# A decoder layer in split fp32: the first cross-attention Q projected inside the last self-attention tile

### What does this kernel compute?

```python
# x, ctx: 16 x 64 x 512 fp32 (1024 tokens); S = 64
def self_attn(x):                                  # 32 heads of 16
    q, k, v = split(clip(x @ Wqkv.T, -8, 8), 3)
    q, k = layernorm(q) * q_w + q_b, layernorm(k) * k_w + k_b
    scores = q @ k.T / 4 + alibi                   # causal
    return softmax(scores) @ v @ Wout.T
def cross_attn(x, ctx):                            # 8 groups, 4 query heads each, of 128
    Q, K, V = x @ Wq.T, ctx @ Wk.T, ctx @ Wv.T
    return softmax(causal(Q @ K.T / 128**0.5)) @ V @ Wd.T
def ffn(x):                                        # 8 experts, mean over the 2 highest gates
    return mean(top2(relu(x @ W_e + b_e), x @ W_gate + b_gate))
x = layernorm(x + self_attn(x))
x = layernorm(x + cross_attn(x, ctx))
x = layernorm(x + ffn(x))
```

### What was edited?

The four Q projections of group 0, first half, move from the head of cross-attention into the last self-attention step; their outputs, split, are kept in the upper half of `xt`'s columns. `WV` is split first and used in step 6, `WK` in step 7. Tile statistics are taken one tile a step, tiles 0 to 3 are normalised by the end of step 5 (their root on GpSimd), tiles 4 to 6 in the last step, tile 7 at the head of cross-attention. K of the second half is projected before the first cross-attention step, V of it in two parts within. At the start GpSimd's weight splits wait for tile 0's norm, and VectorE clips V of tile 0 and splits its Q before it normalises tile 1.

```diff
-        WK, CTX0, WV, CTX1, WQ = range(0, 1), range(1, 5), range(5, 6), range(6, 10), range(10, 14)
-        BY_DVE = CTX0[1:]
-        EARLY = range(NT - 2)
+        WV, CTX0, WK, WQ, CTX1 = range(0, 1), range(1, 5), range(5, 6), range(6, 10), range(10, 14)
+        BY_DVE = CTX0[1:2]
+        EARLY, MIDDLE = range(TH), range(TH, NT - 1)
# TensorE, self-attention
+            def project_q0(h):
+                wait_later(pe, WQ[h])
+                pe.wait_ge(nt.lo, TH)
+                pe.wait_ge(*((top["k_lo"], 1), (y_added, NT - 1), (q_lo, 1), (q_lo, 2))[h])
+                for c in range(C):
+                    last = products(nc, R[1 - h % 2][:, :], [a[:, h, c * DK:(c + 1) * DK] for a in wq0],
+                                    [a[:, c, 0:HALF] for a in top["xt"]], start=(c == 0), stop=(c == C - 1))
+                last.then_inc(q_done, 1)
             def step(i):                       # step 6, between turn_probs(i, 1) and weigh(i, 0)
-                elif one:
-                    pe.wait_ge(y_added, NT - 2)
-                    wait_later(pe, WK[0])
-                    project_kv(0)
+                else:
+                    pe.wait_ge(v_clipped, NT)
+                    project_kv(1)
+            def last_step(i):
+                scores(i)
+                turn_att(i - 1)
+                pe.wait_ge(nt.lo, 1)
+                project_kv(0)
+                pe.wait_ge(masked, 4 * i + 2)
+                nt.turn(pe, EARLY[2:], BANKS)
+                project_out(i - 1)
+                turn_probs(i, 0, False)
+                turn_probs(i, 1, False)
+                project_q0(0)
+                weigh(i, 0)
+                turn_probs(i, 2, False)
+                weigh(i, 1)
+                turn_probs(i, 3, False)
+                project_q0(1)
+                weigh(i, 2)
+                weigh(i, 3)
+                project_q0(2)
+                turn_att(i)
+                project_q0(3)
+                project_out(i)
# VectorE, self-attention
+            def last_step(i):                  # ... mask, row_max_of, att_lo, split_lo, sums, probs_lo
+                q0_lo(0)
+                x_stat(i - 1)
+                probs_lo(i, 2)
+                probs_lo(i, 3)
+                gather(i, 0)
+                q0_lo(1)
+                gather(i, 1)
+                chain = Chain(dve, x_step, 2)
+                x_aggregate(MIDDLE, chain)
+                cols = slice(MIDDLE[0], MIDDLE[-1] + 1)
+                rsqrt(nc, chain, nt.mv[:, cols, 1], nt.rstd[:, cols], nt.tmp[:, cols])
+                nt.shift(MIDDLE)
+                q0_lo(2)
+                att_lo(i)
+                q0_lo(3)
+                add_out(i)
             clip_qk(1, 1)
+            clip_v(0)
+            spread_q0()
             first(1, chain0)
             weights_lo((12, 14))
-            clip_v(0)
# GpSimd, self-attention
             def step(i):
+                if i == TH + 1:
+                    invert_x()
...
             split_x(1)
-            weights_lo((9, 11, 13, 15))
+            pool.wait_ge(qk_normed, 1)
+            weights_lo((9, 11))
             pool.wait_ge(par_in, 32)
             split_k(0)
             spread_k(0)
-            pool.wait_ge(zeroed, 2)
-            spread_q(0)
             split_x(2)
+            weights_lo((13, 15))
# TensorE, cross-attention
             turn_v(0)
-            project_q(0, 0, 0)
-            nt.turn(pe, LATE, BANKS)
-            scores(0, (0, 1))
-            scores(0, (2, 3))
+            scores(0, range(TH))
+            nt.turn(pe, LATE[0:2], LATE_BANKS)
+            turn_scores(0)
+            nt.turn(pe, LATE[2:], LATE_BANKS)
+            project_k(1, 0, 1)
             pe.wait_ge(nt.lo, NT)
-            turn_scores(0)
-            step(0, 0, 0)
+            step(0, 0, 0, first=True)
```

More of the change, by code:

```diff
@@ L121, in self_attention @@
         tmp2 = sb("tmp2", [P, 2])
-        halves = sb("halves", [P, 3, 2])
+        tmp_x = sb("tmp_x", [P, TH])
+        halves = sb("halves", [P, 3, TH])
         shift_qk = sb("shift_qk", [P, 2])
@@ L133, in self_attention @@
         FIRST = [(R[0][:, :], R[1][:, :], SC[:, 2, :]), (SC[:, 0, :], SC[:, 1, :], R[0][:, :])]
-        BANKS = [R[0], R[1], SC[:, 0, :], SC[:, 1, :], R[0], T[1]]
+        BANKS = [R[1], R[0], SC[:, 0, :], SC[:, 1, :]]
+        q0 = [a[:, :, HALF:].rearrange("p t (b h s) -> p t b h s", b=2, h=HG) for a in top["xt"]]
+        wq0 = [a[:, 2 * C:3 * C, :] for a in top["big"]]
+        q_done, q_hi, q_lo = top["q_done"], top["q_hi"], top["q_lo"]
         raw_in = [sem(f"raw_in{i}") for i in range(SLOTS)]
@@ L335, in project_out, with project_kv @@
                 elif i == NT - 2:
-                    pe.wait_ge(top["k_lo"], 1)
+                    pe.wait_ge(nt.lo, 2)
                 else:
-                    pe.wait_ge(nt.lo, 2)
+                    pe.wait_ge(q_lo, 3)
                 for c in range(C):
-                    last = products(nc, R[1][:, :], [a[:, c, :] for a in ot], [a[:, c, :] for a in wout],
+                    last = products(nc, R[i != NT - 2][:, :], [a[:, c, :] for a in ot], [a[:, c, :] for a in wout],
                                     start=(c == 0), stop=(c == C - 1))
                 last.then_inc(y_done, 1)
[L344 to L348, removed]
-                                    [a[:, 2 * c, :] for a in wqkv], start=(c == 0), stop=(c == C - 1))
-                if C - 1 in cs:
-                    last.then_inc(top[("k_done", "v_done")[j]], 1)
+            def project_kv(j):
+                wait_later(pe, (WK, WV)[j][0])
+                for c in range(C):
+                    wait_later(pe, CTX0[c])
+                    last = products(nc, R[1 - j][:, :], [a[:, j, c * DK:(c + 1) * DK] for a in wkv],
+                                    [a[:, 2 * c, :] for a in wqkv], start=(c == 0), stop=(c == C - 1))
+                last.then_inc(top[("k_done", "v_done")[j]], 1)
+            def project_q0(h):
+                wait_later(pe, WQ[h])
+                pe.wait_ge(nt.lo, TH)
+                pe.wait_ge(*((top["k_lo"], 1), (y_added, NT - 1), (q_lo, 1), (q_lo, 2))[h])
+                for c in range(C):
+                    last = products(nc, R[1 - h % 2][:, :], [a[:, h, c * DK:(c + 1) * DK] for a in wq0],
+                                    [a[:, c, 0:HALF] for a in top["xt"]], start=(c == 0), stop=(c == C - 1))
+                last.then_inc(q_done, 1)
             def step(i):
-                one, two = i + 1 < NT, i + 2 < NT
+                two = i + 2 < NT
                 scores(i)
@@ L357, in step @@
                     turn_att(i - 1)
-                if one:
-                    turn_k(i + 1)
+                turn_k(i + 1)
                 if two:
@@ L366, in step @@
                     project(i + 2, 0, R[0][:, :])
-                elif one:
+                else:
                     pe.wait_ge(v_clipped, NT - 1)
                     project(NT - 1, 2, R[0][:, :])
-                if one:
-                    turn_q(i + 1)
+                turn_q(i + 1)
                 if i > 0:
                     project_out(i - 1)
-                turn_probs(i, 0, one)
-                turn_probs(i, 1, one)
+                turn_probs(i, 0, True)
+                turn_probs(i, 1, True)
                 if two:
@@ L378, in step @@
                     project(i + 2, 1, R[1][:, :])
-                elif one:
-                    pe.wait_ge(y_added, NT - 2)
-                    wait_later(pe, WK[0])
-                    project_kv(0)
+                else:
+                    pe.wait_ge(v_clipped, NT)
+                    project_kv(1)
                 weigh(i, 0)
-                turn_probs(i, 2, one)
+                turn_probs(i, 2, True)
                 weigh(i, 1)
-                turn_probs(i, 3, one)
+                turn_probs(i, 3, True)
                 if two:
@@ L389, in step @@
                     project(i + 1, 2, R[0][:, :], range(0, 2))
[L390 to L393, removed]
-                else:
+                else:
+                    pe.wait_ge(y_added, NT - 2)
+                    nt.turn(pe, EARLY[0:1], BANKS)
                     pe.wait_ge(top["vt_out"], 1)
-                    pe.wait_ge(y_added, NT - 1)
-                    nt.turn(pe, EARLY[0:2], BANKS)
+                    nt.turn(pe, EARLY[1:2], BANKS)
                 weigh(i, 2)
@@ L416, in _ @@
                 pe.wait_ge(w_lo[m], NU // 2)
-            for i in range(NT):
+            for i in range(NT - 1):
                 step(i)
[L419 to L424, removed]
+            last_step(NT - 1)
         @block.scalar
@@ L510, in later, with q0_hi @@
                     nc.scalar.activation(later_unit(0, m), raw[:, m % SLOTS, :], ACT.Copy).then_inc(later_hi, 1)
+            def q0_hi(h):
+                act.wait_ge(q_done, h + 1)
+                nc.scalar.activation(q0[0][:, :, :, h, :],
+                                     R[1 - h % 2][:, :].rearrange("p (t b s) -> p t b s", b=2, s=S),
```

(198 more changed lines are left out.)

17 lines of the change are left out of this document (6 added, 11 removed).

### Where does the old version spend its time?

How to read it: one execution, slowest core, us unless ns; L and a number is a source line. 1 busy time by engine, 2 the same in 40 slices (tenths; PEclk the granted TensorE clock), 3 DMA queues, 4 the chain that set the end, 5 groups by cost and what they waited for, 6 DMA issues and landing times. The chain is left out here.

```text
span 998.1 us, 14438 instructions
## 1 busy us (share of the span) xinstructions
PE 937.4 (94%) x5184; PEld 764.0 (77%) x5184; DVE 540.7 (54%) x917; ACT 430.0 (43%) x788; POOL 361.5 (36%) x343
## 2 busy tenths in 40 slices
PE   6599999867999999999999999999999799999994
PEld 4478888655788888888888888888888668888883
DVE  6888888864444344433434444343444746555546
ACT  5566667552443534533543434345234314334323
POOL 5687777631340243223313402412330402222312
PEclk9799999978999999999999999999999799999998
DMA  9311110201120120111101101201102041111002
GB/s 326 117 33 32 33 33 23 85 22 55 43 64 1 43 64 11 54 40 42 42 21 42 57 6 42 63 0 42 53 0 85 1 171 43 43 42 42 0 0 84
DMA packets 25544, 49.91 MB, mean 50 GB/s; under 512 B 3488, under 2 KB 3488, under 8 KB 25120
## 3 DMA queue, kind: packets, MB, share of 16 engines
q1 hardware_dynamic: 25504, 49.39, 16.1%
HBM read 43.09 MB, written 2.10 MB: 45 GB/s over the span
## 5 line engine op out<-in xcount | busy, mean ns | idle before, releaser
L1308 DVE TENSOR_TENSOR q_lo<-cR,q_hi 128x512 fp32r<-128x512 f32 x64 | 44.3, 692 | 134.0 <-ACT q_hi L1215 134.0
L1432 POOL TENSOR_TENSOR c_probs<-c_probs,c_mx 128x1024 f32<-128x1024 f32 x16 | 30.5, 1903 | 225.9 <-DVE c_mx L1347 225.9
L59 PE MATMUL cR<-wd_hi,c_ot_lo 128*128 128x512 f32 x256 | 102.2, 399 | 0.0
L59 PE MATMUL eF<-big_hi,x_cols_lo 128*128 128x512 f32 x256 | 100.0, 391 | 1.1 <-PEq L963 1.1
L61 PE MATMUL cR<-wd_hi,c_ot_hi 128*128 128x512 f32 x256 | 100.6, 393 | 0.0
L59 PE MATMUL cR<-x_cols_hi,big_lo 128*128 128x512 f32 x256 | 100.2, 391 | 0.0
L60 PE MATMUL cR<-wd_lo,c_ot_hi 128*128 128x512 f32 x256 | 100.1, 391 | 0.0
L61 PE MATMUL cR<-x_cols_hi,big_hi 128*128 128x512 f32 x256 | 100.1, 391 | 0.0
L61 PE MATMUL eF<-big_hi,x_cols_hi 128*128 128x512 f32 x256 | 99.7, 390 | 0.0
L60 PE MATMUL eF<-big_lo,x_cols_hi 128*128 128x512 f32 x256 | 99.7, 390 | 0.0
L60 PE MATMUL cR<-x_cols_lo,big_hi 128*128 128x512 f32 x256 | 99.7, 389 | 0.0
(11 more groups left out here) (238 smaller groups left out, 2312.0 us busy)
## 6 DMA issues: line engine op xcount, KB each, us to landing
raw<-in_w_q SPq DMA_DIRECT2D x32, 256.0 KB, 2.9
raw<-in_w_d SPq DMA_DIRECT2D x32, 256.0 KB, 2.9
raw<-in_w_e SPq DMA_DIRECT2D x8, 1024.0 KB, 5.4
raw<-in_w_kv SPq DMA_DIRECT2D x16, 256.0 KB, 2.8
v_st<-v_st SPq DMA_DIRECT2D x32, 128.0 KB, 2.3
raw<-in_w_qkv SPq DMA_DIRECT2D x12, 256.0 KB, 4.8
x_tok<-in_x_rows SPq DMA_DIRECT2D x1, 2048.0 KB, 11.1
raw<-in_ctx_cols SPq DMA_DIRECT2D x8, 256.0 KB, 4.6
```

What stands on the lines that cost most here:

```text
L59: nc.tensor.matmul(out, ll, rh, start=start, stop=False)
L1308: return nc.vector.tensor_tensor(dst, src, hi.bitcast(F32), ALU.subtract).then_inc(done, 1)
L1432: nc.gpsimd.tensor_tensor(v2, v2, mx[:].unsqueeze(2).broadcast_to([P, 4 * TH, S]), ALU.subtract).then_inc(shifted, 1)
```

### How fast was the old version?

| | before |
|---|---|
| median of 3 runs (lowest to highest) | 1000.58 us (999.81 to 1002.31) |
| the profiled execution, its span | 1000.31 us, 998.1 us |
| busy: PE, PEld | 937.4 us (94%), 764.0 us (77%) |
| busy: DVE, ACT, POOL | 540.7 us (54%), 430.0 us (43%), 361.5 us (36%) |
| mean granted TensorE clock | 0.971 |

### What did the forecast say?

TensorE, busy 94% of the span, was taken to set the end, with gains only in its waits and low clock. 1000.6 - 22 (passage) - 1.5 (start) + 0.5 (middle tiles) = 977.6 us; predicted 977.5, 971.5 to 985.5 in 8 of 10 cases.

### What happened to the run time?

Change in run time: -2.2%.

| | before | after |
|---|---|---|
| median (lowest to highest) | 1001.32 us (999.81 to 1002.31, 4 runs) | 979.31 us (978.59 to 979.86, 4 runs) |
| ratio, 95% interval | | 0.9781 (0.9764 to 0.9798) |
| the profiled execution, its span | 1000.31 us, 998.1 us | 978.76 us, 976.9 us |
| mean granted TensorE clock | 0.971 | 0.982 |

The account below looks back on a forecast made before the run.

Parts of the forecast that it names:

- the passage between the two attentions: Self- to cross-attention, 175 to 190 and 200 to 240 us: 22 of TensorE's 27 us lost to waits and low clock return.
- the start: Before step 0, where TensorE waits 10.67 us: freeing VectorE's first root from GpSimd's interference gains 1.5 us.
- the middle tiles: Middle tiles of self-attention: extra statistics and a root on GpSimd may cost 0.5 us.
- VectorE's queue: Last self-attention tile: VectorE has some 27 us of work in about 30 us, so some TensorE waits stay.
- The V projection without the wait for the residual sum: Passage between the attentions: this projection now waits only for V's clip and the split inputs; no separate size given.
- The strongest way to slower: Last tile: projections wait on VectorE's longer queue, clock stays low, 68 instead of 59 us, total 1009 us; slower 0.03.
- the first root on VectorE: Start: freed of GpSimd's slowing, about 2 us; the second root is still overlapped and the step waits for all weights.

### Why was the prediction right?

977.5 us was forecast, 979.3 us measured. That it came out so close is partly luck: against its terms the passage between the two attentions gave 1.7 us more than forecast, and the start, the middle tiles and a stretch without a term together 3.3 us less.

The main cause is independent work in TensorE's waits at the passage from self-attention to cross-attention. The forecast said that the K projection and the four Q projections would fill waits and half-clock stretches worth 27 us there, that 22 of them would come back, and that no matmul would be saved. That is what happened: between the scores of step 6 and the second step of cross-attention TensorE now needs 96.96 us instead of 120.69 us for the same matmuls, 23.7 us less. Of that, 15.4 us are TensorE's standstill, which fell from 19.5 to 4.0 us, and 8.3 us are the low clock: the same matmuls kept TensorE busy for 101.2 us at a granted clock of 0.89 before, and for 92.9 us at 1.00 now. The largest share is Q's place: with only the four Q projections put back behind the last tile the kernel took 990.6 us, 11.3 us more, with a granted clock of 0.80 and then 0.50 in the last tile. VectorE's queue there was sized well: forecast as 27 us of work in 30 us, it was 25.4 us in 31.0 us.

The forecast lumped everything that acts there into one sum. The runs divide it. The later weights split sooner are a cause of their own, which the forecast did not price: with the Q projections put back and seven of these splits moved behind the last tile's probabilities besides, the time rose to 996.1 us, since GpSimd scaled the last tile's attention only after 8.61 us of splits and TensorE waited 7.4 us for it. The V projection without the wait for the residual sum, which the forecast named, is worth 3.5 us together with VectorE's new queue: with the wait and the old queue back the kernel took 982.8 us. By its trace the dear part is not the sum but the three splits ahead of it, which took VectorE 4.71 us beside GpSimd where the one in the new order takes 0.72 us; the wait and the queue were not tried apart.

The strongest way to slower, VectorE's longer queue keeping the clock low through the last tile, did not come: in the profiled execution the granted clock stayed at 1.00 there, with no wait above 0.3 us inside the tile.

The step that missed is the term "may cost 0.5 us" for the statistics and the root in the middle tiles: it measured 1.95 us, four times as much, in the step that works on tile 5 (23.85 instead of 21.90 us). In four other kernels with the same step it was 1.3 to 3.2 us, the most where the clock fell in it. The root of tiles 0 to 3 is fifteen small operations on GpSimd, ahead of the shift of tile 5's scores (the subtraction of the row maxima). The last of them starts at 152.73 us, and the shift, which started at 151.31 us before, starts at 152.88 us with a kernel that was 0.8 us ahead. TensorE, which had no listed wait in this step before, then waits 0.82 and 0.95 us. With twelve of the fifteen operations left out, the step was 1.44 us shorter and the kernel took 976.9 us. The rest goes with the statistics on VectorE, ahead of the masking of the scores.

The start was also over-sized, 1.5 us against 0.9 us in the two traces, and even that is not firm, since the first scores start at 35.56 to 36.60 us in five kernels with the new start and at 36.69 and 36.91 us in two with the old one. The forecast's reason held for the first root on VectorE, whose two-element operations all take about 0.17 us now; but the first step waits for the weights split behind the second root, and Q's split was moved onto VectorE, where it took 3.52 us next to GpSimd instead of 1.40 us on GpSimd. With the old start put back the median was the same 979.3 us, so the runs do not show that the start helps at the end.

Last, 1.3 us of the lead go at the passage to the experts, where the code is unchanged and the forecast had no term. The change is not shown to cause them: with the same code and nearly the same waits this stretch took from 39.84 to 41.94 us in seven traces, by how long TensorE ran at the low clock in it.

On the slow VectorE operations the Trainium skill, page "SBUF — State Buffer", section "Who interferes with whom", says that a VectorE instruction with two SBUF inputs contends with a GpSimd instruction that reads SBUF, and that one waits until the other is through. The traces agree: with VectorE's old queue back, the second and the third weight split ended 0.54 us after the GpSimd operation beside them, and GpSimd's subtraction behind the first split took 2.33 us instead of 1.91 us. At the start of the kernel before, a two-element operation of VectorE's second root that took 1.82 us ended at 30.39 us, where a GpSimd operation ended at 30.37 us.

### What carries over to other kernels?

Where a pipeline runs out of tiles, look first for later work whose inputs are already there, and place it between the dependent steps of the last tile: here 11 us of projections made the last tile no longer (31.0 us with them, 31.8 us without) and took the low clock away with the waits. Place the preparation of that work, splits above all, so that it does not stand in the queue ahead of what the last tile waits for. A short serial chain on an engine that is mostly idle is not free if it stands ahead of a step that TensorE waits for: here twelve operations of 0.2 us cost 1.4 us.

### What did the runs show of the hardware?

A short wait can bring the low clock. With the Q projections put back behind the last tile, TensorE waited once for 2.08 us, until 203.83 us; its 64-column matmuls took 0.28 us each at 205.78 us and 0.40 us from 206.23 us on, and the clock was down before the next wait, of 2.83 us. Whether a wait brings it varies between executions. In the step that works on tile 5, five kernels with the same code there have waits of 0.8 us and then 0.3 to 0.95 us: in three traces the granted clock stays at 1.00, in two, with waits of 0.8 and 0.6 us, it is 0.79 from 162 to 170 us, and the step is over 1 us longer. So one trace does not give the price of such a wait.

GpSimd's operations on 2 to 4 elements of each row last 0.20 us but start every 0.28 us when each depends on the last, so the fifteen of the root of tiles 0 to 3 take 4.0 us; VectorE's take 0.16 us every 0.20 us.
